# Two graph layers on eight cores: the first loads in one flat array, and the warm matmuls moved

## What was changed

Four inputs (x, the weights of the first layer, the small tensors, the identity) become one flat array, in which each load's block lies whole, in the order of the loads. Each transfer has the same bytes for each partition as before. Eighteen warm matmuls stand first in TensorE's queue, the eight behind the first transposes are gone, and eleven stand ahead of the first transposes of P.

```diff
-def build(nc, x, adj, adj_t, w_cat_t, smalls, identity, out):
+def build(nc, front, adj, adj_t, out):
...
-    x_rows = x.rearrange("(p t) d -> p t d", p=P)
+    widths = [len(X_LOADS[0]) * D, K * 2 * D, len(X_LOADS[1]) * D, len(X_LOADS[2]) * D, SMALL, P]
+    starts = [P * sum(widths[:n]) for n in range(len(widths))]
+    parts = [front[a:a + P * w].rearrange("(p c) -> p c", p=P) for a, w in zip(starts, widths)]
+    x_part = [parts[0], parts[2], parts[3]]
+    w_cat_t, smalls, identity = parts[1], parts[4], parts[5]
...
-                sp.dma_start(xs[:, tiles, :], x_rows[:, tiles, :]).then_inc(x_loaded[n], 16)
+                sp.dma_start(xs[:, tiles, :], x_part[n].rearrange("p (t d) -> p t d", d=D)).then_inc(x_loaded[n], 16)
...
             pe.wait_ge(warm_ready, 1)
-            keep_warm(single[0][:], 9)
+            keep_warm(single[0][:], 18)
...
             transpose1(0)
             transpose1(1)
-            keep_warm(single[0][:], 8)
             linear(0)
             linear(1)
...
+            keep_warm(single[0][:], 11)
             transpose_p(0)
             attend(0, 0)
```

More of the change, by code:

```diff
@@ L30 @@
 ACT_HALVES = (1, 3, 5, 7)
-def build(nc, x, adj, adj_t, w_cat_t, smalls, identity, out):
-    N, D = x.shape
+def build(nc, front, adj, adj_t, out):
+    N, D = out.shape
     T = N // P
@@ L38, in build @@
     G = T // 2
-    assert D == 2 * P and w_cat_t.shape == (P, K * 2 * D) and smalls.shape == (P, K * H + 2 * H + D)
+    SMALL = K * H + 2 * H + D
+    assert D == 2 * P and front.shape == (P * (T * D + K * 2 * D + SMALL + P),)
     S_COL, N_COL, HC = H, H + 1, H + 2
@@ L774, with front @@
     rows = [np.asarray(L1_gnn_a)[0, :, 0], np.asarray(L1_gnn_a)[1, :, 0], np.asarray(L0_gnn_b)]
+    w_rows = w_cat_t.reshape(k, P, -1).transpose(1, 0, 2).reshape(P, -1)
+    smalls = np.concatenate([np.asarray(L1_gnn_W).reshape(k, P, -1).transpose(1, 0, 2).reshape(P, -1)]
+                            + [np.broadcast_to(r, (P, r.size)) for r in rows], axis=1)
+    def front(xc):
+        tiles = xc.reshape(P, t, din)
+        blocks = [tiles[:, list(group)] for group in X_LOADS]
+        blocks = [blocks[0], w_rows, blocks[1], blocks[2], smalls, np.eye(P, dtype=np.float32)]
+        return np.concatenate([b.ravel() for b in blocks])
     shared = {
@@ L777 @@
         "adj_t": tiled.transpose(2, 1, 3, 0).reshape(P, t, -1),
-        "w_cat_t": w_cat_t.reshape(k, P, -1).transpose(1, 0, 2).reshape(P, -1),
-        "smalls": np.concatenate([np.asarray(L1_gnn_W).reshape(k, P, -1).transpose(1, 0, 2).reshape(P, -1)]
-                                 + [np.broadcast_to(r, (P, r.size)) for r in rows], axis=1),
-        "identity": np.eye(P, dtype=np.float32),
     }
-    per_core = [{f"in_{k}": np.ascontiguousarray(v) for k, v in {"x": x[c], **shared}.items()} for c in range(CORES)]
+    per_core = [{f"in_{k}": np.ascontiguousarray(v) for k, v in {"front": front(x[c]), **shared}.items()} for c in range(CORES)]
     nc = bacc.Bacc("TRN2", target_bir_lowering=False, num_devices=CORES)
```

## The program it belongs to

```python
# x [8,1024,256], adj [1024,1024] int32, one item per core
h = relu(layernorm(x))
mi, mj = h @ Wi.T, h @ Wj.T                      # W [256,512], split in two
x = x + deg * (mi + b) + adj @ mj                # deg = adj.sum(1)
h = relu(layernorm(x)) @ W2                      # [1024,128]
e = leaky_relu(h @ a0 + (h @ a1).T, 0.2) - 1e9 * (1 - adj)
x = x + concat([softmax(e) @ h, h])
```

## Baseline

| what | value |
|---|---|
| time, median of 3 | 83.0 us (82.63 to 83.61) |
| the profiled execution | 82.88 us; spans of the cores 77.8 to 81.0 us |
| core 0, span | 80.0 us |
| core 0, busy: TensorE, VectorE, ScalarE | 68.0, 52.2, 49.4 us |
| core 0, granted clock 0 to 28 us | 1.00 |
| core 0, granted clock 28 to 52 us | 0.99 |
| core 0, granted clock 52 to 58 us | 0.50 |
| core 0, granted clock 58 to 60 us, then to the end | 0.97, 1.00 |
| core 0, chain: last spreading transposes | from 50.00, 0.34 us |
| core 0, chain: transposes of tiles 2 and 3 | from 14.67, 0.44 us |
| core 0, chain: the transposes of P that follow the first `attend` | from 57.16, 1.43 us |
| core 3, granted clock 8 to 10, 10 to 14, 14 to 18 us | 0.54, 0.50, 0.88 |

### Profiler output for the unedited kernel

How to read it: one execution, slowest core, us unless ns; L and a number is a source line. 1 busy time by engine, 2 the same in 40 slices (tenths; PEclk the granted TensorE clock), 3 DMA queues, 4 the chain that set the end, 5 groups by cost and what they waited for, 6 DMA issues and landing times.

```text
span 80.0 us, 1375 instructions; the slowest of 8 cores (77.8 to 81.0 us)
## 1 busy us (share of the span) xinstructions
PE 68.0 (85%) x457; PEld 58.6 (73%) x457; DVE 52.2 (65%) x134; ACT 49.4 (62%) x87; POOL 26.6 (33%) x51
## 2 busy tenths in 40 slices
PE   4950499999979999999999995149999999999970
PEld 1300435777847899999999993048999989999960
DVE  1001679879359449989999554377478999995420
ACT  4300070268698794299998185889987599864000
POOL 1000439216924642499994349700000000000000
PEclk9999999999999999999999999855599999999999
DMA  0979999999999999972000000000000030030431
GB/s 20 131 100 324 397 387 300 297 332 307 307 348 325 352 313 307 287 280 96 14 0 8 0 0 4 0 0 0 0 0 0 8 131 0 0 131 0 131 98 33
DMA packets 4038, 11.54 MB, mean 144 GB/s; under 512 B 448, under 2 KB 960, under 8 KB 4032
## 3 DMA queue, kind: packets, MB, share of 16 engines
q1 hardware_dynamic: 3888, 11.40, 45.5%
q10 hardware_dynamic: 144, 0.07, 0.7%
HBM read 10.42 MB, written 1.05 MB: 143 GB/s over the span
## 4 chain that ended last, share of the span: by engine, by line
PE 68%; DMA 9%; DVE 8%; ACT 6%; issue 5%; DVEq 0%; ACTq 0%
PE single L745 14%; PE pair L595 11%; PE single L654 10%; PE single L655 9%; DMA xs<-in_x 9%; PE pair L590 7%; PE single L601 4%; DVE adj_t_raw L531 4%; PE pair L626 3%; PE pair L635 2%; PE single L626 2%; PE single L635 2%; PE single L590 2%; DVE adj_t_raw L552 2%; ACT adj_t_raw L328 1%
## 5 line engine op out<-in xcount | busy, mean ns | idle before, releaser
L745 PE MATMUL single<-hh,adj_t_raw 128*128 128x128 f32 x128 | 16.6, 285 | 0.0
L654 PE MATMUL single<-mj_hi,adjT 128*128 128x258 f32 (+1 forms) x64 | 16.1, 291 | 0.0
L745 PEld LDWEIGHTS single<-hh,adj_t_raw 128*128 128x128 f32 x128 | 15.7, 200 | 0.3 <-DVE adj_t_raw L552 0.3
L655 PE MATMUL single<-mj_lo,adjT 128*128 128x256 f32 x64 | 15.6, 282 | 0.0
L595 PE MATMUL pair<-ident,adj_t_raw 128*128 128x128 f32 x64 | 9.9, 305 | 2.9 <-ACT adj_t_raw L368 2.9
L531 DVE CUSTOM_DVE_ANT_0 adj_t_raw<-adj_t_raw,mask_raw 128x1024 f32<-128x1024 f32 (+1 forms) x9 | 10.2, 1139 | 3.1 <-ACT adj_t_raw L328 3.1
L654 PEld LDWEIGHTS single<-mj_hi,adjT 128*128 128x128 f32 x64 | 12.1, 189 | 0.2
L655 PEld LDWEIGHTS single<-mj_lo,adjT 128*128 128x128 f32 x64 | 12.1, 188 | 0.0
L394 DVE BATCH_NORM_STATS2 stats<-xs 128x6 f32<-128x256 f32 x16 | 6.4, 421 | 8.2 <-DMA xs<-in_x 7.9
L595 PEld LDWEIGHTS pair<-ident,adj_t_raw 128*128 128x128 f32 x64 | 8.6, 160 | 3.3 <-ACT adj_t_raw L368 3.1
L210 POOL TENSOR_SCALAR rstd<-moments 128x1 f32<-128x1 f32 (+1 forms) x12 | 3.8, 318 | 18.8 <-DVE moments L398 18.5
(11 more groups left out here) (69 smaller groups left out, 109.8 us busy)
## 6 DMA issues: line engine op xcount, KB each, us to landing
adj_t_raw<-in_adj_t SPq DMA_DIRECT2D x8, 512.0 KB, 13.6
mask_raw<-in_adj SPq DMA_DIRECT2D x8, 512.0 KB, 19.7
out<-xs SPq DMA_DIRECT2D x3, 256.0 KB, 2.6
xs<-in_x SPq DMA_DIRECT2D x2, 256.0 KB, 7.9
wl_raw<-in_w_cat_t SPq DMA_DIRECT2D x1, 512.0 KB, 8.6
xs<-in_x SPq DMA_DIRECT2D x1, 512.0 KB, 9.7
small<-in_smalls SPq DMA_DIRECT2D x1, 384.0 KB, 9.6
out<-xs SPq DMA_DIRECT2D x1, 128.0 KB, 1.9
```

Of the source, the lines that this page charges most:

```text
L654: nc.tensor.matmul(bank[:, 0:width], w, mj_hi[:, j, 0:width], start=j == 0, stop=False)
L655: ins = nc.tensor.matmul(bank[:, 0:D], w, mj_lo[:, j, :], start=False, stop=j == T - 1)
L745: ins = nc.tensor.matmul(o_bank[t % O_BANKS][:, 0:H], pT[t % 2][:, j, :], hh[:, j, 0:H], start=j == 0, stop=j == T - 1)
```

## Measured

Run time went down by 5.3%.

The changed kernel takes 78.62 us (median of 4 runs, 77.79 to 79.02), beside 83.31 us for the kernel before in the same comparison (82.63 to 84.14). The ratio is 0.947, with a 95% interval of 0.934 to 0.959. Ratios leave out the executions in which one die ran slowed, while medians are over all, so a ratio need not be the quotient of the two medians.

What follows compares the result with a forecast made beforehand. TensorE was taken to bound the kernel nearly throughout, held by its clock and queue: 83.0 - 2.2 (late warm matmuls) - 0.7 (eight removed) + 1.0 (low front clock) - 0.2 (layout) = 80.9 us, range 79.2 to 82.5.

Steps and rivals of the forecast that it cites:

- The size of the layout's gain: Loads of x at the front: the new layout keeps the packet sizes, so it gives only 0.2 us.
- The first x tiles set only part of the front: Front: slowest cores wait 6.99 us for first x tiles, but the second transposes wait for VectorE's centred tiles at 13.96 us.
- 0.7 us from the eight warm matmuls taken out of the queue: Front, behind the first transposes: removing eight warm matmuls of 3.41 us gives back only about 0.7 us, not 3.4.
- About 1 us lost to a low clock in front: First products: TensorE mostly idle until 13.96 us without the eight, so a low clock costs about 1 us on average.
- 2.2 us from the eleven late warm matmuls: Before the first P rows: they keep the clock, about 2.7 us less TensorE time, 2.2 counted as ScalarE and VectorE are nearly full.

## Review

### Why the prediction was right in its direction and wrong in its size

The main cause of the measured outcome is how x lies in memory. In the kernel before, each partition's x starts 8 KB behind the last one's, and all eight cores load it at once; the first x tiles were in use only at 5.9 to 8.5 us. With the new layout they are in use at 3.8 to 4.7 us. With the layout alone and all warm matmuls as before the kernel took 79.93 us, 2.7% (2.1 to 3.2%) less than before. With only the warm matmuls changed it took 81.67 us, and when x was then padded to a pitch of 9 KB, nothing else changed, 78.52 us. So, with these warm matmuls, the pitch is worth about 3.1 us of the 4.7. (These two ran in different comparisons, in which the kernel before had medians of 82.81 and 83.47 us.) Why this pitch is slow is not shown.

- **The size of the layout's gain (wrong; this is the step that failed).** The prediction said that the packets keep their sizes and gave the layout 0.2 us. It was worth 2.2 us by the ratio and 2.9 by the medians with the old warm matmuls, and about 3 with the new ones. The packets do keep their sizes, as the pages before and after show:

```profile
DMA packets 4038, 11.54 MB, mean 144 GB/s; under 512 B 448, under 2 KB 960, under 8 KB 4032
```

```profile
DMA packets 4039, 11.56 MB, mean 150 GB/s; under 512 B 448, under 2 KB 960, under 8 KB 4032
```

But equal packets did not take equal time: between 2 and 4 us core 0's DMA engines were busy 0.96 of the time at 131 GB/s before, and 0.92 at 251 GB/s after (means of the eight cores 152 and 265 GB/s). The hint stood in the page of before: DMA engines 0.8 to 0.96 busy at 100 and 131 GB/s between 2 and 6 us, and 324 to 397 GB/s between 6 and 10 us. The Trainium skill, "DMA: Bandwidth & Descriptors", section "Latency and other measured facts", has a row on row pitches in HBM at large powers of two, with 207 GB/s at 512 KiB and 103 at 4 MiB, and padding or contiguous tiles as the cure. The cure worked here with one KB of padding; in these runs the slow pitch was as small as 8 KB, and the measurement decides.
- **The first x tiles set only part of the front (right, and it mattered).** The prediction said that the second transposes wait mostly for the centred tiles of the second pair (the x tiles with their mean taken off), and only 0.7 us for the warm matmuls. In the kernel after, core 0's chain runs through the second x load, landed at 8.29 us, and VectorE. That wait moved by 2.3 us (13.36 to 11.03) because the loads came early, a path that the prediction named and did not price. The wait of 6.99 us for the first tiles that it gave to the slowest cores is core 0's; over the eight cores these tiles were in use at 5.9 to 8.5 us.
- **0.7 us from the eight warm matmuls taken out of the queue (wrong).** With the layout and the late eleven kept and only the front warm matmuls put back as before, the kernel took 78.52 us beside 78.62: nothing. With the layout but without the late eleven it took 79.93 us with the old front warm matmuls and 79.52 with the new, so 0.4 us at most. With the layout and the eight put back, TensorE sat idle for 1.48 us on core 0 behind them, waiting for VectorE's centred tiles.
- **About 1 us lost to a low clock in front (the loss was there with the old layout, but taking out the eight was not what made the clock fall).** The prediction put the loss down to the eight warm matmuls no longer standing behind the first transposes. In the profiled execution of the kernel before, the granted clock had already fallen to the half level (1.2 of 2.4 GHz) in front on 5 of 8 cores. With the old layout and the new warm matmuls it fell on 6 of 8. Where it fell the longest, 10 matmuls ran in 4 us beside 20 on a core that kept it. In the changed kernel it fell on one core in the profiled execution; that core's first neighbour product, the first matmul of the sum over neighbours, came at 25.55 us beside 23.20 to 24.11 on the others, and its span was 77.1 us beside 74.7 to 75.7. By the Trainium skill, "TensorE: Matmul & The Clock Gate", section "What's actually happening", the clock has these two states and recent business of the array chooses between them; the trace agrees: in the run with the old layout and the new warm matmuls, core 0 had no TensorE work from 10 to 12 us, before its low stretch. How often it falls varies: without the late eleven, the same front lost its clock on 4 of 8 cores. Over four executions each, 21 of 32 cores had a mean clock below 0.99 with the old layout and the new warm matmuls, 7 of 32 once x was padded to 9 KB, and 6 of 32 in the changed kernel. So the faster loads make the fall rarer; the earlier x tiles shorten TensorE's wait behind the warm matmuls, which would fit, but that link is not shown. With the new layout and the eight put back it was 3 of 8 cores in the profiled execution and 8 of 32 over four, so the eight do not keep the clock. With the old layout the first neighbour product came at 26.39 us on average over the cores in the kernel before and at 26.45 us with only the warm matmuls changed: gain and loss cancelled there.
- **2.2 us from the eleven late warm matmuls (right mechanism, sized too high).** They ran at 0.23 us each, ended half a microsecond before the first P transposes, and the clock stayed at 1.00, all as forecast. Without them the kernel took 79.52 us beside 78.62: 0.9 us by the medians, 1.6 by the ratios. With the old front warm matmuls it took 79.93 us without them and 78.52 with them: 1.4 us. On core 0 the stretch from the leaky step behind the last spreading transposes to the last step on x went from 27.26 to 25.91 us, 1.35 us. The prediction found 2.7 us less TensorE time and took off too little for the other engines. The first P rows, the row tiles' softmax behind the late warm matmuls, hang on ScalarE, as these windows of core 0 show (length; busy time and count of matmuls, weight loads, VectorE, ScalarE, GpSimd; clock, DMA share, GB/s), after (50 to 55.1 us, ScalarE 5.10 us busy of 5.10, the clock at 1.00):

```profile
50.00:55.10 5.10, 4.46 (x32) 3.60 (x32) 4.02 (x8) 5.10 (x11) 0.00 (x0) 1.00 0.00 0
```

and before, with the clock low, ScalarE being 5.52 of 5.60 us busy all the same:

```profile
53.00:58.60 5.60, 5.42 (x26) 5.09 (x27) 3.07 (x6) 5.52 (x11) 0.00 (x0) 0.54 0.00 0
```

A faster TensorE can give back only what ScalarE's exponentials and leaky steps leave.

Together: 2.2 to 3.1 us from the layout, nothing to 0.4 from the front warm matmuls, 0.9 to 1.6 from the late ones. That sums to 3.1 to 5.1 us, and the 4.7 measured (the interval of the ratio allows 3.4 to 5.5 us) lies in it. How much of the layout's share comes through the rarer clock falls, and how much through the waits alone, stays open.

### What to carry to other kernels

When the DMA engines are busy and the rate is a third of what the same kernel reaches later, look at the pitch between partitions in memory before the packet sizes: here, padding an 8 KB pitch to 9 KB was worth as much as a full rearrangement (78.52 beside 78.62 us). Warm matmuls paid where TensorE would have gone into a stretch of its own work with a fallen clock; what they gave was capped by the engine that filled the same stretch, here ScalarE. Judge a warm-up per core and over several executions, since the same code kept its clock on some cores and lost it on others.

### What the runs showed of the hardware that was not expected

- With a pitch of 8 KB between the 128 partitions' pieces the first loads ran at little more than half the rate. From 2 to 4 us the eight cores moved 152 GB/s on average in the kernel before and 162 with one flat array that held x at this pitch, against 270 with x padded to 9 KB (core 0: 131, 198 and 258). Pieces of the same size at 9 KB were as fast as whole blocks (265). Whole blocks lie at pitches of 2 and 4 KB, so a power of two alone does not make a pitch slow. It was not tried with one core alone, so whether it needs all eight is open; nor was any pitch with gaps tried but 8 and 9 KB.
- Transfers that had no part in the pitch took longer with it: the identity (64 KB, whole before and after, on another queue) took 7.3 us to land on core 0 before, 3.5 with x padded, and 4.1 after. These are the DMA issues of core 0 (issuing engine, count, size, us to landing), before:

```profile
wl_raw<-in_w_cat_t SPq DMA_DIRECT2D x1, 512.0 KB, 8.6
...
ident<-in_identity ACTq DMA_DIRECT2D x1, 64.0 KB, 7.3
```

and with the 9 KB pitch:

```profile
wl_raw<-in_w_cat_t SPq DMA_DIRECT2D x1, 512.0 KB, 5.9
...
ident<-in_identity ACTq DMA_DIRECT2D x1, 64.0 KB, 3.5
```

- At the start of the program the granted clock reads 1.00 while warm matmuls of 512 columns start 0.43 us apart, twice the spacing they have later; in the changed kernel they do so until 5.84 us and only then speed up, and the late ones run at 0.23 us. I read this as the half level: here the spacing of like matmuls told the clock better than that column.
